# A gated cross-attention and feed-forward block on one core: softmax row sums by VectorE from a second exponential, and transposed inverses in place of denominator matmuls

## The chip, the cores and the metric

The kernel runs on one core of one Trainium2 chip. The metric is the device time of the program in microseconds (us). Before the change three runs gave a median of 188.98 us (188.95, 188.98 and 191.12).

## What is computed

The reference is one layer with two gated branches. `x` has 2 x 1024 rows of 256, the context 2 x 64 rows of 256, there are 16 heads of 16 columns, and all is float32:

```python
q, k, v = heads(_layernorm(x) @ Wq + bq), heads(ctx @ Wk + bk), heads(ctx @ Wv + bv)
scores  = einsum('bhqd,bhkd->bhqk', q, k) / sqrt(16) + mask * -1e9
out     = einsum('bhqk,bhkd->bhqd', softmax(scores), v)
x = x + tanh(g_xattn) * (merge(out) @ Wo + bo)
h = qat_lora_linear(_layernorm(x), W_fc, b_fc, A_fc, B_fc)      # fake-quantised W (8 bits) plus a rank-16 branch
x = x + tanh(g_ffn) * qat_lora_linear(gelu(h), W_proj, b_proj, A_proj, B_proj)
```

What matters here is the softmax: each row of 64 exponentials is divided by its sum, once for each of the 16 heads and each of the 2048 rows.

## The kernel before

**Tiling.** The 2048 rows are worked in 4 chunks of 512 rows (c = 0 to 3). The texts count them from 0, so the change, "from chunk 2 on", touches c = 1, 2 and 3. Heads come in 8 units u of two heads: a unit's scores are 128 query rows (partitions) by 4 row tiles x 2 heads x 64 keys, that is a tile of 128x512. Units 0 to 3 make half m = 0 of the model width, units 4 to 7 half m = 1.

**One chunk.** TensorE makes the scores (L1022). VectorE adds the mask and moves them into `shifted` (L698) and takes the row maxima (L704). GpSimd subtracts the maxima in place (L320). TensorE transposes `shifted` into a PSUM bank, keys on the partitions (`transpose_shifted`, L1033), and ScalarE takes the exponential out of the bank into `probsT` (`exponentials`, L435). For each half m TensorE then multiplies `probsT` by a matrix of ones, which gives every row's denominator already in the layout of the output (`denominators`, L1042), and by the values (`weighted_values`, L1049). The division is a guess and one Newton step: ScalarE takes Ln and Exp(-x) (`guess_inverse`, L440 and L444), VectorE does three 128x512 operations (`normalise`, L710 to L716) and leaves the transposed attention output `oT`. TensorE projects it (`project`, L1059, in two halves m that add up in PSUM), VectorE adds it to `x` (L724), and a second layer norm follows on VectorE (L633, L639, L645) and GpSimd (L284, L288). TensorE transposes the result (L897), and the feed-forward half `up` (L1083, L1087, L1096) runs with Gelu and a high and low split on ScalarE (L514, L519) and VectorE (L744).

**What is laid beside it.** The second feed-forward product of the chunk before, `down` (L1105, four tiles t of two halves with 8 matmuls each), runs in the attention part of the next chunk. Its low-rank branch needs a small turn for each tile: ScalarE copies 32 columns out (`copy_t2`, L448), TensorE transposes them (`turn_t2`, L1113), ScalarE and VectorE split them (`t2_high` L454, `t2_low` L750), TensorE adds the last product (`finish_down`, L1121), and VectorE adds the tile to `x` (`gated_ffn`, L757). Chunk c + 1's first layer norm is made there too: statistics on VectorE (L633), the inverse deviation on GpSimd (`inverse_deviation`, `mean_offsets`), the scaling on ScalarE (`normalise_input`, L429), transposes (L897), copies (L405) and queries (L906).

**Order.** Every engine's order of instructions is written out by hand. An engine works strictly down its own list and waits on semaphores. `bank_sequence` fixes which PSUM bank each result goes to. ScalarE loads a table of functions twice a chunk (L571 ahead of Gelu, L622 ahead of Exp).

## Time and profile before

| | before |
|---|---|
| median of 3 runs | 188.98 us |
| the profiled execution's own time | 189.93 us |
| its span, first to last instruction | 188.2 us |
| TensorE (PE) busy | 174.0 us, 92% |
| VectorE (DVE) busy | 132.2 us, 70% |
| ScalarE (ACT) busy | 122.8 us, 65% |
| GpSimd (POOL) busy | 81.3 us, 43% |

The time of the profiled execution is 1.73 us more than its span, and 0.95 us above the median of the three runs. Busy shares are means over the span; stages of a chunk differ, and the rows further down show them in time.

### The profile page before, as it was taken

To read this page: it belongs to the slowest core of one execution; us is meant where nothing else is said; L and a number is where in the kernel's file an instruction comes from. 1 tells how busy PE (TensorE), PEld (TensorE's weight loads), DVE (VectorE), ACT (ScalarE), POOL (GpSimd) and SP (SyncE) were. 2 spreads that over 40 slices of the span, in tenths; PEclk is the share of its full clock that TensorE was granted. 3 is DMA by queue.
4 is the path that set the end of the run, shared out by engine and by line. 5 is a ranking of instruction groups with operands and counts; after the bars stand their busy time and mean duration, and the time that the engine had idled before them with its cause. 6 is when DMAs were issued, how large, how long until landed. Compare 5 with 4: busy or idle time off the path is not lost.

```text
span 188.2 us, 3388 instructions
## 1 busy us (share of the span) xinstructions
PE 174.0 (92%) x1239; PEld 130.3 (69%) x1239; DVE 132.2 (70%) x281; ACT 122.8 (65%) x219; POOL 81.3 (43%) x110
## 2 busy tenths in 40 slices
PE   6899889899969999999999989999999999889991
PEld 5476535657749936977789648867799369666991
DVE  2759999963789749755999287756996387835424
ACT  2372679778999776463798875354997851369631
POOL 3529888579460763265262603390626102600000
PEclk9999999999999999999999999999999999999999
DMA  5899000000500000001000000000000000000003
GB/s 164 238 335 323 12 0 5 2 0 2 201 26 0 0 3 28 28 28 31 0 2 3 0 28 30 2 28 30 3 0 0 0 31 28 30 28 0 3 0 111
DMA packets 10026, 8.38 MB, mean 45 GB/s; under 512 B 3181, under 2 KB 9738, under 8 KB 10010
## 3 DMA queue, kind: packets, MB, share of 16 engines
q1 hardware_dynamic: 9554, 8.03, 13.4%
q8 instruction: 10, 0.16, 0.4%
q10 hardware_dynamic: 456, 0.14, 0.3%
q14 instruction: 6, 0.05, 0.1%
HBM read 6.07 MB, written 2.10 MB: 43 GB/s over the span
## 4 chain that ended last, share of the span: by engine, by line
PE 56%; DVE 23%; ACT 7%; DMA 4%; issue 4%; POOL 2%; SPq 1%; DVEq 0%; POOLq 0%
PE ps L1105 15%; PE ps L1083 8%; PE ps L1087 7%; PE ps L906 5%; DMA wfc_sb<-in_L_ffn_W_fc 4%; PE ps L1033 4%; PE ps L1059 4%; PE ps L1022 3%; PE ps L1096 3%; DVE shifted L698 3%; DVE row_max L704 3%; DVE ps L710 2%; DVE oT L712 2%; PE ps L897 2%; DVE stats L633 2%
## 5 line engine op out<-in xcount | busy, mean ns | idle before, releaser
L320 POOL TENSOR_TENSOR shifted<-shifted,row_max 128x512 f32<-128x512 f32 x32 | 32.8, 1045 | 32.9 <-DVE row_max L704 32.9
L1105 PE MATMUL ps<-wprojT,h_hi 128*128 128x288 f32 x128 | 36.3, 309 | 0.0
L1105 PE MATMUL ps<-wprojT,h_lo 128*128 128x288 f32 x128 | 34.6, 295 | 0.0
L744 DVE TENSOR_TENSOR h_lo<-ps,h_hi 128x512 fp32r<-128x512 f32 x32 | 22.1, 691 | 8.6 <-ACT h_hi L519 8.6
L514 ACT ACTIVATE ps<-ps,bias_cols,wscale 128x512 f32<-128x512 f32 x32 | 23.9, 747 | 5.2 <-PE ps L1096 5.2
L435 ACT ACTIVATE probsT<-ps 128x512 f32<-128x512 f32 x32 | 18.3, 597 | 9.3 <-PE ps L1033 9.1
L1105 PEld LDWEIGHTS ps<-wprojT,h_hi 128*128 128x128 f32 x128 | 24.1, 188 | 0.3
L1105 PEld LDWEIGHTS ps<-wprojT,h_lo 128*128 128x128 f32 x128 | 24.1, 188 | 0.3
L1083 PE MATMUL ps<-x2T_hi,wfcT 128*128 128x512 f32 x64 | 21.1, 420 | 0.7 <-DVE h_lo L744 0.6
L698 DVE TENSOR_TENSOR shifted<-ps,mask_neg 128x512 f32<-128x512 f32 x32 | 20.6, 682 | 0.1
L704 DVE TENSOR_REDUCE row_max<-shifted 128x8 f32<-128x512 f32 x32 | 20.4, 676 | 0.0
L1033 PEld LDWEIGHTS ps<-ident,shifted 128*128 128x128 f32 x128 | 14.3, 140 | 8.6 <-issue 5.0
L1033 PE MATMUL ps<-ident,shifted 128*128 128x128 f32 x128 | 18.6, 278 | 1.4 <-ACT probsT L435 0.8
L519 ACT ACTIVATE h_hi<-ps 128x512 fp32r<-128x512 f32 x32 | 19.2, 599 | 1.0
L1087 PE MATMUL ps<-x2T_lo,wfcT 128*128 128x512 f32 x64 | 19.8, 400 | 0.0
L750 DVE TENSOR_TENSOR t<-ps,t 64x128 fp32r<-64x128 f32 x16 | 4.7, 295 | 21.1 <-ACT t L454 20.8
L284 POOL TENSOR_TENSOR var_eps<-moments,epsilon 128x2 f32<-128x2 f32 (+1 forms) x13 | 2.6, 198 | 35.8 <-DVE moments L639 35.8
L1059 PE MATMUL ps<-wo_sb,oT 128*128 128x256 f32 x64 | 15.5, 385 | 0.2
L1083 PEld LDWEIGHTS ps<-x2T_hi,wfcT 128*128 128x128 f32 x64 | 11.0, 188 | 5.6 <-DVE h_lo L744 2.4
L906 PE MATMUL ps<-xnT,wq_sb 128*128 128x512 f32 x28 | 13.4, 600 | 0.7 <-ACT xnT L405 0.7
L1087 PEld LDWEIGHTS ps<-x2T_lo,wfcT 128*128 128x128 f32 x64 | 11.8, 188 | 2.9
L448 ACT ACTIVATE t_rows<-ps,lora_gain 128x128 f32<-128x128 f32 x16 | 5.9, 367 | 11.9 <-PE ps L1105 11.9
(142 smaller groups left out, 322.1 us busy)
## 6 DMA issues: line engine op xcount, KB each, us to landing
wfc_sb<-in_L_ffn_W_fc SPq DMA_DIRECT2D x2, 512.0 KB, 7.6
wproj_sb<-in_L_ffn_W_proj SPq DMA_DIRECT2D x1, 1024.0 KB, 8.3
wproj_sb<-in_x SPq DMA_DIRECT2D x2, 512.0 KB, 5.0
out<-x_front SPq DMA_DIRECT2D x8, 128.0 KB, 1.7
out<-wproj_sb SPq DMA_DIRECT2D x8, 128.0 KB, 1.7
x_front<-in_x SPq DMA_DIRECT2D x2, 256.0 KB, 3.5
x_front<-in_x SPq DMA_DIRECT2D x1, 512.0 KB, 6.6
wk_sb<-in_L_xattn_Wk SPq DMA_DIRECT2D x1, 256.0 KB, 6.5
```

The lines of the kernel that those rows point to most:

```text
L320: nc.gpsimd.tensor_tensor(scores, scores, row_max[:, u].unsqueeze(2).broadcast_to([P, HH, KC]), ALU.subtract)\
L514: nc.scalar.activation(bank(key), bank(key), ACT.Gelu, bias=bfc_cols[:, f:f + 1], scale=wscale[:, 0:1])\
L519: nc.scalar.activation(h_hi[:, f], bank(("up", c, f)), ACT.Copy).then_inc(h_hi_ready, 1)
L698: nc.vector.tensor_tensor(shifted[:, u], bank(key).rearrange("p (t j k) -> p t j k", t=T, j=2), mask_neg[:, tiles].unsqueeze(2).broadcast_ ...
L704: nc.vector.tensor_reduce(row_max[:, u], shifted[:, u].rearrange("p t j k -> p (t j) k"), AX_X, ALU.max)\
L744: nc.vector.tensor_tensor(h_lo[:, f], bank(key), h_hi[:, f].bitcast(F32), ALU.subtract)\
L906: last = nc.tensor.matmul(dst, wq_sb[:, k, m * P:(m + 1) * P], xnT[:, k], start=(k == 0), stop=(k == KD - 1))
L1033: last = nc.tensor.transpose(dst[:, t * P:(t + 1) * P], shifted[:, u, t].rearrange("p j k -> p (j k)"), ident[:])
L1059: last = nc.tensor.matmul(dst[:, t % 2 * D:(t % 2 + 1) * D], oT[:, m, t * P:(t + 1) * P], wo_sb[:, m], start=(m == 0 and t % 2 == 0), stop ...
L1083: nc.tensor.matmul(dst, wfcT[:, k, f * P:(f + 1) * P], x2T_hi[:, k], start=(k == 0), stop=False)
L1087: nc.tensor.matmul(bank(("up", c, f)), wfcT[:, k, f * P:(f + 1) * P], x2T_lo[:, k], start=False, stop=False)
L1105: last = nc.tensor.matmul(dst[:, 0:DOWN], h[:, f, t * P:(t + 1) * P], wprojT[:, f], start=(f == 0 and n == 0), stop=(f == FC - 1 and n == ...
```

## The change

For c = 1, 2 and 3 the denominators are no longer made on TensorE. For each unit ScalarE takes a second exponential, of `shifted` in SBUF in place, after the transpose has read it (`exponentials_by_rows`). VectorE sums it along the keys (`row_sums`, a reduction of 128x512 to 128x8), and for each half m takes the reciprocals of 32 sums a partition (`inverse_sums`). GpSimd spreads them to 128x512 (`spread_inverse`), TensorE transposes the four 128x128 blocks into the bank that the denominators had (`inverse_rows`), ScalarE copies the bank out (`inverse_out`), and `normalise` is one multiplication on VectorE. `guess_inverse` and two of the three operations of `normalise` go. Chunk 0 keeps the old way.

```diff
+            def spread_inverse(c, m):
+                pool.wait_ge(inverse_ready, nth(c - 1, KD, m))
+                nc.gpsimd.tensor_scalar(inv_rows[:, m].rearrange("p t (h d) -> p t h d", d=DH),
+                                        inv_sum[:, :, m * HH:(m + 1) * HH].unsqueeze(3).broadcast_to([P, T, HH, DH]),
+                                        1.0, 0.0, ALU.mult, ALU.add).then_inc(inverse_spread, 1)
...
+                if c:
+                    spread_inverse(c, 0)
                 if 0 < c < LAST:
                     inverse_deviation(0, slice(0, T), c + 3)
                     mean_offsets(c + 1)
+                if c:
+                    spread_inverse(c, 1)
...
+            def exponentials_by_rows(c, u):
+                wait_full(act, ("shiftT", c, u))
+                nc.scalar.activation(shifted[:, u], shifted[:, u], ACT.Exp).then_inc(probs_ready, 1)
...
+            def inverse_out(c, m):
                 key = ("den", c, m)
                 wait_full(act, key)
+                nc.scalar.activation((den_ln, den_guess)[m][:], bank(key), ACT.Copy).then_inc(freed(key), 1)
...
+            def row_sums(c, u):
+                dve.wait_ge(probs_ready, nth(c - 1, UNITS, u))
+                nc.vector.tensor_reduce(row_sum[:, :, 2 * u:2 * u + 2], shifted[:, u], AX_X, ALU.add)\
+                    .then_inc(sums_ready, 1)
+
+            def inverse_sums(c, m):
+                heads = slice(m * HH, (m + 1) * HH)
+                dve.wait_ge(sums_ready, nth(c - 1, UNITS, m * PAIRS + PAIRS - 1))
+                nc.vector.reciprocal(inv_sum[:, :, heads], row_sum[:, :, heads]).then_inc(inverse_ready, 1)
+
+            def normalise(c, m):
+                den, o = ("den", c, m), ("o", c, m)
+                wait_read(dve, den)
+                wait_full(dve, o)
+                nc.vector.tensor_tensor(oT[:, m], bank(o), (den_ln, den_guess)[m][:], ALU.mult).then_inc(freed(o), 1)
...
+            def inverse_rows(c, m):
+                pe.wait_ge(inverse_spread, nth(c - 1, KD, m))
                 key = ("den", c, m)
+                dst = claim(key)
+                for t in range(T):
+                    last = nc.tensor.transpose(dst[:, t * P:(t + 1) * P], inv_rows[:, m, t], ident[:])
+                done(last, key)
```

The orders of all engines in the attention part move with it. On TensorE:

```diff
                 transpose_shifted(c, 2)
+                down(c - 1, 1, 1)
                 transpose_shifted(c, 3)
-                down(c - 1, 1, 1)
+                turn_t2(c - 1, 0)
                 transpose_shifted(c, 4)
-                turn_t2(c - 1, 0)
+                down(c - 1, 2, 0)
                 transpose_shifted(c, 5)
-                denominators(c, 0)
+                turn_t2(c - 1, 1)
+                weighted_values(c, 0)
                 transpose_shifted(c, 6)
-                weighted_values(c, 0)
                 transpose_shifted(c, 7)
+                inverse_rows(c, 0)
...
             def attention_body(c):
                 attention_start(c)
-                denominators(c, 1)
+                down(c - 1, 2, 1)
                 weighted_values(c, 1)
-                finish_down(c - 1, 1)
                 for pair in range(2):
                     project(c, 0, pair)
-                down(c - 1, 2, 0)
+                finish_down(c - 1, 1)
+                inverse_rows(c, 1)
+                down(c - 1, 3, 0)
+                down(c - 1, 3, 1)
                 for pair in range(2):
                     project(c, 1, pair)
+                turn_t2(c - 1, 2)
                 transpose_normed("xT", 0, c + 1, range(T))
-                down(c - 1, 2, 1)
-                down(c - 1, 3, 0)
-                turn_t2(c - 1, 2)
-                down(c - 1, 3, 1)
+                turn_t2(c - 1, 3)
                 finish_down(c - 1, 2)
                 queries(c + 1, 0)
-                turn_t2(c - 1, 3)
```

The banks move too: transposes of `shifted` rotate over three banks where they had two, and `down` tiles 0 to 2 may be open at once.

**TensorE, attention part of c = 2.** Before, from the transposes of unit 4 to the first projection (L1033 transposes of `shifted`, L1113 `turn_t2`, L1042 denominators, L1049 values, L1121 `finish_down`, L1059 projection):

```order
L1033 MATMUL ps<-ident,shifted 128x128 x4
L1113 MATMUL ps<-ident,t_rows 128x128
L1033 MATMUL ps<-ident,shifted 128x128 x4
L1042 MATMUL ps<-probsT,pair_ones 32x512 x4
L1033 MATMUL ps<-ident,shifted 128x128 x4
L1049 MATMUL ps<-probsT,v_blocks 32x512 x4
L1033 MATMUL ps<-ident,shifted 128x128 x4
L1121 MATMUL ps<-bprojT,t 128x256
L1113 MATMUL ps<-ident,t_rows 128x128
```

Now, from the transpose of unit 5 on (L1105 transposes of `shifted`, L1195 `turn_t2`, L1131 values, L1114 the transposed inverses, L1203 `finish_down`, L1187 `down`):

```order
L1105 MATMUL ps<-ident,shifted 128x128 x4
L1195 MATMUL ps<-ident,t_rows 128x128
L1131 MATMUL ps<-probsT,v_blocks 32x512 x4
L1105 MATMUL ps<-ident,shifted 128x128 x8
L1114 MATMUL ps<-ident,inv_rows 128x128 x4
L1203 MATMUL ps<-bprojT,t 128x256
L1187 MATMUL ps<-wprojT,h_hi 128x288
```

The turn of `down` tile 1, which stood behind the transposes of all eight units, stands ahead of the values and of the transposes of units 6 and 7.

**ScalarE, attention part of c = 2.** Before, from the third exponential on (L435 exponentials out of the bank, L448 `copy_t2`, L440 and L444 the guess, L454 `t2_high`, L571 the table load):

```order
L435 ACTIVATE probsT<-ps 128x512 x3
L448 ACTIVATE t_rows<-ps,lora_gain 128x128
L440 ACTIVATE den_ln<-ps 128x512
L444 ACTIVATE den_guess<-den_ln 128x512
L454 ACTIVATE t<-ps 128x128
L435 ACTIVATE probsT<-ps 128x512 x2
L454 ACTIVATE t<-ps 128x128
L440 ACTIVATE den_ln<-ps 128x512
L444 ACTIVATE den_guess<-den_ln 128x512
L571 ACT_TABLE_LOAD
```

Now, from the second exponentials of units 2 and 3 on (L462 the second exponential in SBUF, L458 the first one out of the bank, L480 `copy_t2`, L486 `t2_high`, L467 the copy of the inverses, L611 the table load):

```order
L462 ACTIVATE shifted<-shifted 128x512 x2
L486 ACTIVATE t<-ps 128x128
L458 ACTIVATE probsT<-ps 128x512
L480 ACTIVATE t_rows<-ps,lora_gain 128x128
L458 ACTIVATE probsT<-ps 128x512
L462 ACTIVATE shifted<-shifted 128x512
L458 ACTIVATE probsT<-ps 128x512
L462 ACTIVATE shifted<-shifted 128x512 x3
L467 ACTIVATE den_ln<-ps 128x512
L486 ACTIVATE t<-ps 128x128
L467 ACTIVATE den_guess<-ps 128x512
L611 ACT_TABLE_LOAD
```

Eight second exponentials have come in, the copy for `turn_t2` of tile 1 stands behind four of them and the exponential of unit 5, and the table load stands behind the copy of the second inverses.

**VectorE, attention part of c = 2.** Before, from the row maxima of units 4 to 7 to the end of the first `normalise` (L704 maxima, L633 statistics of the next chunk, L750 `t2_low`, L710 to L716 `normalise`):

```order
L704 TENSOR_REDUCE row_max<-shifted 128x8 x4
L633 BN_STATS stats<-wproj_sb 128x6 x2
L750 TENSOR_TENSOR t<-ps,t 64x128
L710 TENSOR_TENSOR ps<-ps,den_guess 128x512
L712 SCALAR_TENSOR_TENSOR oT<-ps,den_guess 128x512
L716 SCALAR_TENSOR_TENSOR oT<-ps,oT 128x512
```

Now the same stretch (L744 maxima, L761 row sums, L767 reciprocals, L673 statistics, L806 `t2_low`, L679 moments, L773 `normalise`):

```order
L744 TENSOR_REDUCE row_max<-shifted 128x8 x4
L761 TENSOR_REDUCE row_sum<-shifted 128x4x2 x4
L767 RECIPROCAL inv_sum<-row_sum 128x4x8
L673 BN_STATS stats<-wproj_sb 128x6 x2
L806 TENSOR_TENSOR t<-ps,t 64x128
L761 TENSOR_REDUCE row_sum<-shifted 128x4x2 x2
L673 BN_STATS stats<-wproj_sb 128x6 x2
L761 TENSOR_REDUCE row_sum<-shifted 128x4x2
L679 BN_AGGR moments<-stats 128x2 x4
L761 TENSOR_REDUCE row_sum<-shifted 128x4x2
L767 RECIPROCAL inv_sum<-row_sum 128x4x8
L773 TENSOR_TENSOR oT<-ps,den_ln 128x512
```

The first `normalise` now stands behind all eight row sums, both reciprocals and the whole statistics of the next chunk.

## Rows read from the trace of the kernel before

**Rows 1.** The page, part 1: busy time, share of the span, instructions.

```profile
PE 174.0 (92%) x1239; PEld 130.3 (69%) x1239; DVE 132.2 (70%) x281; ACT 122.8 (65%) x219; POOL 81.3 (43%) x110
```

**Rows 2.** Busy time by stretch: length, PE, PEld, DVE, ACT, POOL busy, clock, DMA.

```profile
100.87:126.02 25.15, 24.39 (x161) 17.80 (x160) 17.54 (x43) 15.96 (x32) 11.01 (x15) 1.00 0.05 17
140.98:162.75 21.77, 20.24 (x146) 15.44 (x143) 14.94 (x34) 12.18 (x24) 7.17 (x10) 1.00 0.04 13
```

**Rows 3.** The chain that ended last: start us, us, engine, tensor, line, count.

```profile
103.98 1.06 PE ps L1105 x8
...
105.04 0.44 PE ps L1033 x4
...
106.03 1.04 PE ps L1042 x8
...
121.47 1.73 PE ps L906 x4
...
155.22 0.88 PE ps L1059 x4
```

**Rows 4.** Timeline, PE, c = 2 and 3: start us, us, line, operation, shapes, count.

```profile
112.15 1.90 PE L1059 MATMUL ps<-wo_sb,oT 128*128 128x256 f32 x8
115.19 1.99 PE L1059 MATMUL ps<-wo_sb,oT 128*128 128x256 f32 x8
...
155.06 1.89 PE L1059 MATMUL ps<-wo_sb,oT 128*128 128x256 f32 x8
```

**Rows 5.** Timeline, ScalarE, attention part of c = 2.

```profile
101.86 1.09 ACT L435 ACTIVATE probsT<-ps 128x512 f32<-128x512 f32 x2
103.58 0.60 ACT L435 ACTIVATE probsT<-ps 128x512 f32<-128x512 f32 x1 [0.63 <-PE ps L1033]
104.07 0.36 ACT L448 ACTIVATE t_rows<-ps,lora_gain 128x128 f32<-128x128 f32 x1
104.32 0.60 ACT L435 ACTIVATE probsT<-ps 128x512 f32<-128x512 f32 x1
...
108.25 0.26 ACT L454 ACTIVATE t<-ps 128x128 fp32r<-128x128 f32 x1
108.41 0.59 ACT L435 ACTIVATE probsT<-ps 128x512 f32<-128x512 f32 x1
...
114.96 2.08 ACT L429 ACTIVATE normed<-wproj_sb,mean_off,rstd 128x256 f32<-128x256 f32 x4 [1.39 <-POOL mean_off L297]
```

**Rows 6.** Instructions by line and shape: count, busy us, mean ns, idle before.

```profile
L444 ACT ACTIVATE den_guess<-den_ln 128x512 f32<-128x512 f32 x8 | 5.0, 630 | 0.3
...
L338 POOL TENSOR_SCALAR ctx_twice<-ctxT 128x512 f32<-128x512 f32 x1 | 0.6, 627 | 0.0
...
L675 DVE RECIPROCAL wscale_inv<-wscale 128x1 f32<-128x1 f32 x2 | 0.3, 164 | 0.1
```

**Rows 7.** Timeline, VectorE, attention part of c = 2.

```profile
101.79 2.46 DVE L704 TENSOR_REDUCE row_max<-shifted 128x8 f32<-128x512 f32 x4
...
108.87 0.70 DVE L710 TENSOR_TENSOR ps<-ps,den_guess 128x512 f32<-128x512 f32 x1
...
111.85 0.75 DVE L633 BATCH_NORM_STATS2 stats<-wproj_sb 128x6 f32<-128x256 f32 x2
112.64 0.38 DVE L639 BATCH_NORM_AGGREGATE moments<-stats 128x2 f32<-128x6 f32 x4
...
120.64 0.29 DVE L750 TENSOR_TENSOR t<-ps,t 64x128 fp32r<-64x128 f32 x1 [0.94 <-ACT t L454]
120.97 1.38 DVE L645 TENSOR_SCALAR normed<-wproj_sb,moments,rstd 128x256 f32<-128x256 f32 x4
```

**Rows 8.** Timeline, GpSimd, attention part of c = 2.

```profile
113.37 1.02 POOL L288 TENSOR_TENSOR rstd<-var_eps,minus_half 128x4 f32<-128x4 f32 x1
...
120.07 0.70 POOL L288 TENSOR_TENSOR rstd<-var_eps,minus_half 128x2 f32<-128x2 f32 x1
```

**Rows 9.** The stretch at the very end, columns as in Rows 2.

```profile
183.00:188.20 5.20, 1.38 (x8) 0.81 (x6) 2.29 (x6) 0.81 (x3) 0.00 (x0) 0.95 0.29 101
```

More of the change, by code:

```diff
@@ L21, with ring @@
 EXP_AND_LN = "natural_log_exp_and_others"
-SHIFT_BANKS = (5, 6)
-DOWN_BANKS = (7, 4, 5, 6)
-INPUT_BANKS = (7, 4)
-UP_BANKS = (7, 4, 5, 6, 7, 4, 5, 6)
+FIRST_SHIFT_BANKS = (5, 6)
+RING = (7, 4, 5, 6)
+def ring(c):
+    return tuple(RING[(i + c) % 4] for i in range(4))
 def bank_sequence(chunks):
@@ L42, in bank_sequence @@
-    order += [(("wmaxT", 0), 4)] + values(0, 0) + values(0, 1)
+    order += scores(0, 0) + [(("q", 0, 1), 5), ("v", 4)] + scores(0, 1) + [("aT", 7)]
+    order += [(("shiftT", 0, u), FIRST_SHIFT_BANKS[u % 2]) for u in range(8)]
+    order += [(("wmaxT", 0), 4)]
+    for m in range(2):
+        order += [(("den", 0, m), 2 * m), (("o", 0, m), 2 * m + 1)]
     order += [(("wmaxT", 1), 4), (("wfcT", 0), 5), (("wfcT", 1), 6)]
     for c in range(chunks):
-        if c:
-            order += shifts(c, range(8)) + values(c, 0) + values(c, 1)
-            order += [(("down", c - 1, t), DOWN_BANKS[t]) for t in range(4)]
-        order += [(("proj", c, pair), pair) for pair in range(2)]
-        if c + 1 < chunks:
-            order += [(("xT", c + 1, k), INPUT_BANKS[k]) for k in range(2)] + [(("q", c + 1, m), 2 + m) for m in range(2)]
+        more = c + 1 < chunks
+        if c == 0:
+            proj, inputs, queries = (0, 1), (7, 4), (2, 3)
+        else:
+            r = ring(c - 1)
+            proj, inputs, queries = (2, 3), (r[1], r[3]), (0, 1)
+            order += [(("down", c - 1, t), (r[0], r[1], 1)[t]) for t in range(3)]
+            order += [(("shiftT", c, u), (r[2], r[3], 0)[u % 3]) for u in range(8)]
+            order += [(("den", c, 0), 2), (("o", c, 0), 3), (("den", c, 1), r[2]), (("o", c, 1), 0)]
+            order += [(("down", c - 1, 3), r[0])]
+        order += [(("proj", c, pair), proj[pair]) for pair in range(2)]
+        if more:
+            order += [(("xT", c + 1, k), inputs[k]) for k in range(2)] + [(("q", c + 1, m), queries[m]) for m in range(2)]
@@ L51, in bank_sequence @@
         if c == 0:
             order += [(("bfcT", 0), 5), (("bfcT", 1), 6)]
-        order += [(("x2T", c, k), k) for k in range(2)] + [(("up", c, f), UP_BANKS[f]) for f in range(2)]
-        order += [(("lora1", c), 5 if c + 1 < chunks else 2)] + [(("up", c, f), UP_BANKS[f]) for f in range(2, 8)]
-        if c + 1 < chunks:
+        order += [(("x2T", c, k), proj[k]) for k in range(2)] + ups(c, range(2))
+        order += [(("lora1", c), ring(c)[2] if more else 0)] + ups(c, range(2, 8))
+        if more:
@@ L556, in attention_start @@
                 exponentials(c, 2)
+                exponentials_by_rows(c, 0)
+                copy_t2(c - 1, 0)
+                exponentials(c, 3)
+                exponentials_by_rows(c, 1)
+                exponentials(c, 4)
+                exponentials_by_rows(c, 2)
                 if c == 1:
@@ L795, in attention_first @@
                 layernorm_moments(0, range(T), 3)
-                normalise(0, 1)
+                normalise_first(1)
                 low_a()
@@ L807, in attention_body @@
                 attention_start(c)
+                for u in range(PAIRS):
+                    row_sums(c, u)
+                inverse_sums(c, 0)
                 dve.wait_ge(x_loaded[c + 1], 16)
```

89 lines of the change are left out of this document (54 added, 35 removed).

## The prediction

> **What bounds the kernel now.** I read the page's busy shares first, then the busy time by stretch, then the chain that ended last, then each engine's timeline through the attention part of c = 2. PE is the bound: 92% of the span [rows 1]. The stretch of c = 2 from the first transpose of `shifted` (100.87) to the first `up` matmul (126.02) lasts 25.15 us with PE busy for 24.39; the same part of c = 3, where there is no next chunk to prepare, lasts 21.77 with 20.24 busy [rows 2]. c = 1 repeats c = 2, and c = 3 runs 40.11 us behind c = 2. So the kernel waits for little here: at most 0.76 us in a body chunk and 1.53 in the last one can be won from waits. VectorE and ScalarE have air, but only on average: 16 to 18 us of 25 are busy in c = 2, and what counts is when their results come.
>
> **What leaves PE.** Denominators take 1.04 us for one half m, four transposes 0.44 [rows 3]. Two halves give 2 x (1.04 - 0.44) = 1.2 us less PE work a chunk, 3.6 in all. Only if nothing else becomes late is this a gain.
>
> **Slots of the new work.** By E I mean the exponentials out of a bank, by R the second ones in SBUF. Two E in a row take 1.09 us where one lasts 0.60, so one occupies ScalarE for 0.50; a `copy_t2` occupies 0.25 (104.07 to 104.32) and a `t2_high` 0.16 (108.25 to 108.41) [rows 5]. The trace has no R, but the same function and shape from SBUF: 0.630 us against 0.60 for E [rows 5, 6]. I take a slot of 0.52. Its bounds are 0.40 (clearly under every 128x512 ScalarE row) and 0.63 (no overlap with its neighbour). A row sum reads the 128x512 that a row maximum reads: four in 2.46 us, slot 0.59 [rows 7]. A reciprocal of 32 values a partition: 0.164 for one value [rows 6], I take 0.2. The spread is a broadcasting 128x512 `TENSOR_SCALAR` of GpSimd, 0.63 [rows 6]; the one `normalise` operation left is 0.70 [rows 7]. A result is seen by the next engine about 0.05 later.
>
> **c = 2 walked through.** PE's first part keeps its times; then ScalarE and PE hold each other.
> - E0, E1 at 101.86, E2 at 103.58 behind transpose 2 as before [rows 5]. R0 104.08, `copy_t2` 0 at 104.60. PE now does a `down` half (1.06 [rows 3]) before transpose 3, which is ready at 105.05: E3 105.09, R1 105.59, E4 106.11, R2 106.61, R3 107.13, `t2_high` 107.65, E5 107.81, and only then `copy_t2` 1, 108.31 to 108.67.
> - PE has transpose 4, a `down` half and transpose 5 done at 107.1 and stands at `turn_t2` 1, ahead of the values. **First new wait: 107.1 to 108.7, 1.6 us.** Queued behind it: values 0 (to 109.85), transposes 6 and 7 (110.34, 110.78), which ScalarE waits for.
> - ScalarE, idle from 108.6: E6 110.38, R4 110.88, E7 111.40, R5 111.90, R6 112.42, R7 112.94 to 113.57.
> - VectorE has sums 4 at once, sum 5 from 112.6, two statistics (0.75), sum 6, the moments (0.38), sum 7, the reciprocal: 112.6 + 0.59 + 0.7 + 0.6 + 0.4 + 0.65 + 0.25 = 115.8 [rows 6, 7]. `normalise` 0 to 116.5. PE, done with `down` 2 and values 1 by 113.6, waits. **Second new wait: 113.6 to 116.55, 2.9 us**; the projection of half 0 started at 112.15 before [rows 4].
> - Projection to 118.3 (2 x 0.88 [rows 3]), `finish_down` 1, inverses 1 to 118.9 (GpSimd's spread, behind its 1.02 us power and three small operations [rows 8], is there by 117.5). ScalarE copies them out to 119.55, VectorE normalises to 120.3; PE covers this with both halves of `down` 3, to 121.0. Projection of half 1 starts at 121.0, before at 115.19 [rows 4].
> - ScalarE's table load, which was hidden, stands behind that copy: 119.55 + 1.28 = 120.85, then the four `normalise_input`, 2.08 us [rows 5], to 122.93, `copy_t2` 2 to 123.2. Before they began at 114.96. PE, done at 122.75, turns tile 2, transposes (0.87), waits for both copies and `copy_t2` 3 until 125.65, then has queries (1.73 [rows 3]) until 127.65.
> - The second layer norm: from the start of the half-1 projection to the end of GpSimd's second power were 5.58 us (115.19 to 120.77) and half of the four `normed` operations makes 6.3 [rows 4, 7, 8]. The 0.94 us wait for `t2_high` there [rows 7] is gone. Ready at 121.0 + 6.3 = 127.3, so PE is later, at 127.65. From there transposes 0.87, queries 1.73 and one small matmul: 2.7. **`up` starts at 130.35 in place of 126.02: +4.3.**
>
> **The sum.** c = 2: +4.3. c = 1 also has the copy of `bprojT` among its R, some 0.3 earlier than all that follows: +4.6. c = 3 has no statistics in VectorE's list: R7 ends at 153.7, sum, reciprocal, `normalise` to 155.35, projection to 157.15, inverses to 157.7, copy to 158.35, `normalise` to 159.1. The projection of half 1 starts at 159.1 in place of 155.06 [rows 4], and the layer norm behind it bounds `up`: +4.05. `up` keeps its operations, so nothing is won back. Total +13.0. Against the profiled execution, 189.93 + 13.0 = 202.9; that execution is 0.95 above the median of the three runs, so the median should go from 188.98 to 202.0.
>
> Removed and counted at nothing: Ln, Exp(-x) and two VectorE operations of each half. Their place is taken by more R and sums than they were. The new bank rotation costs nothing: each bank is read well before its next claim in the times above.
>
> **Bounds.** With R at 0.40 four of them come 0.5 us earlier at the turn and eight 1.0 at the end, but VectorE's list behind sum 5 stays: 0.7 us a chunk less, 200. With 0.63 the sum grows by about 0.9 a chunk, 205.
>
> **Rivals.**
> - *The turn does not hold PE* (copies come sooner than I walk them). Then R5 ends at 110.9 and VectorE's list gives `normalise` 0 at 114.85 and the projection at 114.9, 2.75 late: 8 us in all, 197. For it: the wait depends on 1.6 us of ScalarE's list only. Against it: every slot in it has a row. 0.13.
> - *Not slower: the second exponentials hide.* ScalarE's own list from 101.86 to R7 without any wait is 8 x 0.50 + 8 x 0.52 + 0.66 = 8.8, to 110.7; with the last sum, reciprocal and `normalise` the projection of half 0 starts at 112.45, that of half 1 at 112.45 + 1.76 + 0.13 + 0.44 + 2.12 = 116.9, and the layer norm gives `up` at 116.9 + 6.3 + 2.7 = 125.9, 0.1 early. In c = 3 it would still be about 1 late. 189.8 in all. It decides at a start of the half-1 projection of 117.0 in c = 2; I have 121.0. Against it: E6 cannot run before transpose 6, which lies behind the turn, and VectorE's statistics lie between the sums. 0.08.
> - *Faster: PE's work decides alone.* Stretches become 24.39 - 1.2 and 20.24 - 1.2 [rows 2], 2 x 1.95 + 2.7 = 6.6 less: 182.4. It needs also the layer norm to be shorter than 6.3, for which no row speaks. 0.06.
> - *TensorE's clock falls* in the new waits. In both stretches it is 1.00 [rows 2]; at the very end, with PE busy for 1.38 of 5.20 us, it reads 0.95 [rows 9]. At half speed the 4.6 us of PE work between the turn and the projection would double: up to 4.6 more a chunk, 216. PE stays over 80% busy in my timetable. 0.03. The Trainium skill (TensorE: Matmul & The Clock Gate, "HAM oscillation — how this bites in real kernels") says that gaps between groups of matmuls can put the array back to its low clock again and again; by that rule this rival would be the outcome, and at the end of the program the trace agrees that a mostly idle PE loses clock.
>
> **How the numbers follow.** The forecast, 199 to 205 by its bounds, gets 0.66; the turn rival 0.13; the clock and other lateness that I don't see (over 206) 0.07; hidden 0.08; faster 0.06. The range 195 to 206 holds the first two, 0.79. Two per cent (3.8 us) is about what a measurement of this kernel tells from no change. Slower by more: 0.66 + 0.13 + 0.07 = 0.86, within: 0.08, faster: 0.06.
>
> **What the profile would show.** PE idle ahead of `turn_t2` 1, released by ScalarE's `t_rows` copy, about 1.6 us; ScalarE idle about 1.7 us ahead of E6; PE idle about 2.9 us ahead of the first projection, released by VectorE's `oT`, in c = 3 about 2; the projection of half 1 5.8 us later than before within c = 2; `normed` on ScalarE directly behind the table load. I would be wrong if R took much under 0.5 us, if sums did not follow their R in order, or if PE reached the first projection near its old place. A stretch of c = 2 near 29.5 us and of c = 3 near 25.8 bears the sum out.

## The result and the profile after

| | before | after |
|---|---|---|
| median | 189.19 us (4 runs, 188.95 to 191.12) | 209.28 us (4 runs, 208.62 to 211.1) |
| ratio to before | | 1.105, 95% interval 1.095 to 1.115 |
| profiled execution: time, span | 189.93, 188.2 us | 209.2, 207.5 us |
| mean granted clock of TensorE over the span | 0.99 to 1.00 | 0.96 to 0.98 |

Slower, as forecast, but by 20.1 us where 13.0 were forecast: 209.28 lies outside 195 to 206. Medians, lowest and highest times and clocks are here and below of all runs of a kernel, while the ratios leave out runs more than 1.5% above that kernel's fastest, which are runs at a lower clock. The page of the kernel after, part 1 (compare [rows 1]), the clock line of part 2, and the two new groups of part 5:

```profile
PE 176.8 (85%) x1215; PEld 135.3 (65%) x1215; DVE 142.0 (68%) x299; ACT 130.7 (63%) x237; POOL 84.9 (41%) x116
...
PEclk9789999999879997999999999999999999999998
...
L761 DVE TENSOR_REDUCE row_sum<-shifted 128x8 f32<-128x512 f32 x24 | 16.0, 680 | 12.7 <-ACT shifted L462 12.6
...
L462 ACT ACTIVATE shifted<-shifted 128x512 f32<-128x512 f32 x24 | 14.2, 626 | 0.0
```

VectorE and ScalarE gain 9.8 and 7.9 us of work; no engine but PE passes 70%. PE is idle for 30.7 us of its span (207.5 - 176.8) where it was for 14.2. The row sums stand 12.7 us waiting for their exponentials. And five digits of the clock line, in three places, have dropped under 9 in the first half.

Busy time by stretch, columns as in [rows 2]; first the two stretches of attention (c = 2 and 3), first transpose of `shifted` to first `up` matmul, then whole chunks 1, 2 and 3 from one load of the Exp table to the next or to the end:

```profile
110.23:140.41 30.18, 23.74 (x153) 18.11 (x152) 20.67 (x49) 18.57 (x38) 12.07 (x17) 1.00 0.04 14
155.34:182.05 26.71, 20.38 (x138) 15.98 (x136) 18.20 (x40) 14.93 (x30) 8.37 (x12) 1.00 0.03 11
```
```profile
62.60:109.93 47.33, 40.73 (x283) 32.12 (x282) 33.59 (x70) 30.49 (x57) 20.31 (x24) 0.96 0.04 12
109.93:155.06 45.13, 38.69 (x278) 30.27 (x277) 33.48 (x70) 30.21 (x55) 17.85 (x22) 1.00 0.04 13
155.06:207.50 52.44, 41.69 (x255) 33.64 (x253) 29.27 (x60) 28.36 (x55) 9.63 (x12) 0.99 0.06 21
```

The stretches are 30.18 and 26.71 us, forecast were 29.5 and 25.8. The chunks of before, cut the same way, are

```profile
60.24:100.57 40.33, 39.67 (x290) 30.45 (x289) 30.34 (x64) 27.86 (x51) 19.06 (x22) 1.00 0.04 14
100.57:140.68 40.11, 39.35 (x286) 29.98 (x285) 30.34 (x64) 27.59 (x49) 16.59 (x20) 1.00 0.05 15
140.68:188.20 47.52, 41.59 (x263) 33.10 (x261) 26.04 (x54) 25.63 (x49) 8.43 (x10) 0.99 0.07 23
```

so c = 1 grew by 7.0 us, c = 2 by 5.0, c = 3 by 4.9, and chunk 0, which keeps the old way, by 2.4 (62.60 against 60.24). The step that was forecast for the three chunks is 4.6, 4.3 and 4.05. c = 1 repeats c = 2 but for the clock: 0.96 against 1.00.

**The clock.** Five short stretches of after, of 1 us each, columns as in [rows 2], the clock third from the end:

```profile
55.00:56.00 1.00, 0.20 (x5) 0.23 (x9) 0.99 (x2) 1.00 (x2) 0.84 (x1) 1.00 0.00 0
57.00:58.00 1.00, 1.00 (x17) 0.78 (x12) 0.90 (x2) 0.97 (x2) 0.12 (x1) 0.50 0.00 0
78.00:79.00 1.00, 0.00 (x0) 0.00 (x0) 0.93 (x3) 0.00 (x0) 1.00 (x2) 1.00 0.00 0
80.00:81.00 1.00, 1.00 (x3) 0.74 (x3) 0.00 (x0) 0.00 (x0) 0.00 (x0) 0.50 0.38 131
82.00:83.00 1.00, 1.00 (x6) 0.91 (x5) 0.19 (x1) 0.00 (x0) 0.00 (x0) 0.50 0.00 0
```

PE stands still from 76.2 to 79.3 in c = 1, starts, and the clock then reads 0.50 (1.2 GHz in place of 2.4) for about 3.4 us. It reads 0.50 for as long at 8 to 12 and 56 to 60 us too, both in chunk 0, where PE's waits before are much shorter (0.59 and 1.46 us), and for the last 1.3 us, after PE's work is done. "A fall" below is such a stretch. TensorE's timeline shows what that does to the half-0 projection (the last bracket is the wait before it) in c = 1, and the same instructions in c = 2 at full clock:

```profile
79.28 3.21 PE L1141 MATMUL ps<-wo_sb,oT 128*128 128x256 f32 x8 [3.10 <-DVE oT L773]
...
85.46 1.89 PE L1141 MATMUL ps<-wo_sb,oT 128*128 128x256 f32 x8
...
118.05 0.33 PE L1195 MATMUL ps<-ident,t_rows 128*128 128x128 f32 x1 [1.42 <-ACT t_rows L480]
...
126.11 1.99 PE L1141 MATMUL ps<-wo_sb,oT 128*128 128x256 f32 x8 [3.09 <-DVE oT L773]
...
130.63 1.89 PE L1141 MATMUL ps<-wo_sb,oT 128*128 128x256 f32 x8
...
135.52 0.33 PE L1195 MATMUL ps<-ident,t_rows 128*128 128x128 f32 x1 [1.33 <-ACT t_rows L480]
...
170.33 1.99 PE L1141 MATMUL ps<-wo_sb,oT 128*128 128x256 f32 x8 [2.47 <-DVE oT L773]
```

From projection to projection it is 6.18 us in c = 1 and 4.52 in c = 2: one fall costs 1.66 us there. The wait of 3.1 us is in both chunks; a fall followed it in one of them.

The engines behind the two forecast waits, in c = 2: first ScalarE (compare [rows 5]), then VectorE (compare [rows 7]). In this chunk a time less 9.36 is one in the frame of the kernel before, since the Exp table load starts at 109.93 here and at 100.57 there.

```profile
117.61 0.39 ACT L480 ACTIVATE t_rows<-ps,lora_gain 128x128 f32<-128x128 f32 x1
120.01 0.60 ACT L458 ACTIVATE probsT<-ps 128x512 f32<-128x512 f32 x1 [2.00 <-PE ps L1105]
...
121.50 1.67 ACT L462 ACTIVATE shifted<-shifted 128x512 f32<-128x512 f32 x3
...
128.70 0.60 ACT L467 ACTIVATE den_guess<-ps 128x512 f32<-128x512 f32 x1 [4.88 <-PE ps L1114]
129.32 1.28 ACT L611 ACT_TABLE_LOAD   x1
130.62 2.07 ACT L452 ACTIVATE normed<-wproj_sb,mean_off,rstd 128x256 f32<-128x256 f32 x4
```
```profile
121.16 0.69 DVE L761 TENSOR_REDUCE row_sum<-shifted 128x8 f32<-128x512 f32 x1 [1.96 <-ACT shifted L462]
122.16 0.69 DVE L761 TENSOR_REDUCE row_sum<-shifted 128x8 f32<-128x512 f32 x1 [0.32 <-ACT shifted L462]
122.77 0.74 DVE L673 BATCH_NORM_STATS2 stats<-wproj_sb 128x6 f32<-128x256 f32 x2
...
124.98 0.35 DVE L767 RECIPROCAL inv_sum<-row_sum 128x32 f32<-128x32 f32 x1
125.37 0.69 DVE L773 TENSOR_TENSOR oT<-ps,den_ln 128x512 f32<-128x512 f32 x1
```

PE stands at the turn until ScalarE's copy behind E5 ends; transposes 6 and 7 are queued behind the turn; ScalarE is idle 2.0 us before E6; the row sums 4 to 7 follow; PE waits again, for `oT`. Released at 108.69 in the frame of before (forecast 108.7), E6 at 110.65 (110.38), `normalise` 0 at 116.01 (115.8), projections at 116.75 (116.55) and 121.27 (121.0).

### The profile page after: what moved, and what is told of

The parts are those of the page before. It is cut to its first block, busy times and chain, and to the rows that moved or that the text cites. A ratio compares the mean times of both kernels' runs of the same rounds, so it can differ in the third digit from the quotient of the medians.

```text
span 207.5 us, 3385 instructions
## 1 busy us (share of the span) xinstructions
PE 176.8 (85%) x1215; PEld 135.3 (65%) x1215; DVE 142.0 (68%) x299; ACT 130.7 (63%) x237; POOL 84.9 (41%) x116
## 4 chain that ended last, share of the span: by engine, by line
PE 53%; DVE 19%; ACT 18%; issue 4%; DMA 3%; POOL 2%; SPq 0%; DVEq 0%; POOLq 0%
PE ps L1187 10%; PE ps L1165 7%; PE ps L1169 6%; PE ps L978 4%; PE ps L1141 4%; ACT probsT L458 4%; ACT shifted L462 4%; PE ps L1105 4%; PE ps L1094 4%; DMA wk_sb<-in_L_xattn_Wk 3%; PE ps L1178 3%; DVE row_sum L761 3%; DVE shifted L738 2%; DVE row_max L744 2%; ACT normed L452 2%
## 5 line engine op out<-in xcount | busy, mean ns | idle before, releaser
L1187 PE MATMUL ps<-wprojT,h_hi 128*128 128x288 f32 x128 | 36.0, 306 | 0.0
L1187 PE MATMUL ps<-wprojT,h_lo 128*128 128x288 f32 x128 | 34.6, 295 | 0.0
L458 ACT ACTIVATE probsT<-ps 128x512 f32<-128x512 f32 x32 | 18.5, 597 | 13.1 <-PE ps L1105 12.6
L761 DVE TENSOR_REDUCE row_sum<-shifted 128x8 f32<-128x512 f32 x24 | 16.0, 680 | 12.7 <-ACT shifted L462 12.6
L1141 PE MATMUL ps<-wo_sb,oT 128*128 128x256 f32 x64 | 16.9, 410 | 9.1 <-DVE oT L773 9.0
L1187 PEld LDWEIGHTS ps<-wprojT,h_hi 128*128 128x128 f32 x128 | 24.2, 189 | 0.2
L1187 PEld LDWEIGHTS ps<-wprojT,h_lo 128*128 128x128 f32 x128 | 24.1, 188 | 0.2
L1165 PE MATMUL ps<-x2T_hi,wfcT 128*128 128x512 f32 x64 | 21.6, 428 | 0.7 <-DVE h_lo L800 0.6
L1141 PEld LDWEIGHTS ps<-wo_sb,oT 128*128 128x128 f32 x64 | 12.2, 200 | 13.9 <-DVE oT L773 12.0
L744 DVE TENSOR_REDUCE row_max<-shifted 128x8 f32<-128x512 f32 x32 | 20.4, 676 | 0.0
L1169 PE MATMUL ps<-x2T_lo,wfcT 128*128 128x512 f32 x64 | 20.1, 406 | 0.0
L1105 PE MATMUL ps<-ident,shifted 128*128 128x128 f32 x128 | 18.6, 276 | 1.1 <-ACT probsT L458 0.8
L1105 PEld LDWEIGHTS ps<-ident,shifted 128*128 128x128 f32 x128 | 14.4, 140 | 5.8 <-issue 5.0
L462 ACT ACTIVATE shifted<-shifted 128x512 f32<-128x512 f32 x24 | 14.2, 626 | 0.0
```

Of the source, the lines that this page charges most:

```text
L458: nc.scalar.activation(probsT[:, u // PAIRS, u % PAIRS], bank(key), ACT.Exp).then_inc(freed(key), 1)
L462: nc.scalar.activation(shifted[:, u], shifted[:, u], ACT.Exp).then_inc(probs_ready, 1)
L744: nc.vector.tensor_reduce(row_max[:, u], shifted[:, u].rearrange("p t j k -> p (t j) k"), AX_X, ALU.max)\
L761: nc.vector.tensor_reduce(row_sum[:, :, 2 * u:2 * u + 2], shifted[:, u], AX_X, ALU.add)\
L1105: last = nc.tensor.transpose(dst[:, t * P:(t + 1) * P], shifted[:, u, t].rearrange("p j k -> p (j k)"), ident[:])
L1141: last = nc.tensor.matmul(dst[:, t % 2 * D:(t % 2 + 1) * D], oT[:, m, t * P:(t + 1) * P], wo_sb[:, m], start=(m == 0 and t % 2 == 0), stop ...
```

## The experiments

Each was timed in rounds beside the kernel before. "Full-clock time" below is a rough correction: the time less (1 - clock) times the span, averaged over the runs of a kernel. It takes off too much where PE would have stood idle anyway. It is 203.0 for the kernel after and 189.5 for before.

**1. Which wait costs what: the turn.**

```diff
                 transpose_shifted(c, 5)
-                turn_t2(c - 1, 1)
                 weighted_values(c, 0)
...
                 finish_down(c - 1, 0)
+                turn_t2(c - 1, 1)
```

> One edit on the changed kernel: turn_t2 of down tile 1 goes back behind the transposes of units 6 and 7 and the first inverses. If the ping-pong at the turn is real (TensorE waits 1.42 us for the copy in c = 2 and 3, 1.70 in c = 1, and ScalarE then 2.0 us for the transpose of unit 6), the exponential of unit 6 starts about 1.6 us earlier and the first projection too: 1.6 x 3 = 5 us less, 204.3. If VectorE's list behind the sums sets the projection whatever ScalarE does, less than 1 us is won, 208.5 or more. If the time was lost to TensorE's clock alone, nothing follows from this edit beyond 1 us.

Measured: 203.38 us (200.37 to 204.09), ratio 1.062 (1.052 to 1.072), clock 0.971 in the profiled execution. 5.9 us less than after; 4.4 by full-clock time (198.6). The wait at the turn is gone in each chunk, and the one before the half-0 projection of c = 2 falls from 3.09 to 2.37, while a new one of 0.38 stands ahead of the transposed inverses:

```profile
114.22 0.66 PE L1114 MATMUL ps<-ident,inv_rows 128*128 128x128 f32 x4 [0.38 <-POOL inv_rows L338]
...
119.54 1.78 PE L1141 MATMUL ps<-wo_sb,oT 128*128 128x256 f32 x7 [2.37 <-DVE oT L773]
```

(The second row is cut by the end of its view, one matmul short.) Counted from each chunk's Exp table load, the half-0 projection starts 1.60, 1.76 and 1.74 us earlier than in after for c = 1, 2 and 3, 5.1 us in all. The first of the forecast's two waits, and its price of 1.6 us a chunk, are shown.

**2. VectorE's statistics between the sums.** On top of 1 (GpSimd's second spread also moves ahead of its inverse deviation):

```diff
                 row_sums(c, 5)
-                layernorm_stats(0, c + 1, (2, 3))
                 row_sums(c, 6)
-                layernorm_moments(0, range(T), 2 * c + 3)
                 row_sums(c, 7)
...
                 t2_low(c - 1, 1)
+                layernorm_stats(0, c + 1, (2, 3))
+                layernorm_moments(0, range(T), 2 * c + 3)
                 gated_ffn(c - 1, 1)
```

> The edit of turn_late, and for c = 1 and 2 the second pair of statistics and the moments of the next chunk go behind the first normalise on VectorE, both spreads ahead of the inverse deviation on GpSimd. If VectorE's list binds the first projection, it starts another 1.3 us earlier in c = 1 and 2: 201.7. If ScalarE's list binds, as turn_late would then show with its row sums waiting, no more than 0.5 us is won against turn_late.

Measured: 199.68 us (198.12 to 202.63), ratio 1.049 (1.042 to 1.056), clock 0.989. The projection of half 0 in c = 2, which waited 2.37 us in experiment 1, waits less:

```profile
116.38 1.99 PE L1140 MATMUL ps<-wo_sb,oT 128*128 128x256 f32 x8 [1.48 <-DVE oT L772]
```

3.7 us less than in 1, where 2.6 were expected. By full-clock time the step is only 198.6 to 197.8, and by the rows the half-0 projection starts 0.9 us earlier in c = 1 and in c = 2, where 1.3 were expected. The larger part of the 3.7 is clock: one fall ahead of the end in the profiled execution, where experiment 1 had three.

**3. The table load.**

```diff
-                inverse_out(c, 1)
                 act.preload_act_table(ACT.Gelu)
+                inverse_out(c, 1)
```

> One edit on the changed kernel: the Gelu table is loaded ahead of the copy of the second inverses, in time in which ScalarE waits 4.9 us for TensorE. normalise_input starts 1.28 us earlier in c = 1 and 2. If the chain table, normed, transposes, copies, queries sets the start of up there, the second layer norm takes over after about 0.6 us: 1.2 us less in all, 208.0. If the layer norm already binds, no difference, 209.2.

Measured: 212.44 us (210.53 to 214.2), ratio 1.116, clock 0.967: a miss, and of the sign too: 208.0 was expected, or 209.2 if the load held nothing. The queries of c = 2 start 5.07 us behind the half-1 projection here and 5.18 in after, so the load held 0.1 us of anything. PE now waits 0.35 us there for VectorE's `t2_low`, which stands behind the layer norm:

```profile
134.11 0.36 PE L1203 MATMUL ps<-bprojT,t 128*128 128x256 f32 x1 [0.35 <-DVE t L806]
```

The full-clock time is 203.9 against 203.0, the rest is clock: this profiled execution has four falls, all in chunks 1 to 3. In the forecast the load stood on the path; I had not asked what would be late next without it.

**4 and 5. The clock.** Idle matmuls, whose results nobody reads, in the waits of PE. In `fill` they stand ahead of the turn of tile 1 and the half-0 projection; `fill_all` has them also ahead of the turn of tile 3:

```diff
+            def fill_wait(key, after, count):
+                wait_read(pe, after)
+                twice = ident_bf[:].unsqueeze(1).broadcast_to([P, 2, P])
+                for _ in range(count):
+                    nc.tensor.matmul(bank(key)[:, 0:256], ident_bf[:], twice, start=True, stop=True)
...
+                fill_wait(("den", c, 0), ("scores", c, 1, 2), 10)
                 turn_t2(c - 1, 1)
...
                 weighted_values(c, 1)
+                fill_wait(("den", c, 1), ("shiftT", c, 6), 22 if c < LAST else 17)
                 for pair in range(2):
...
+                fill_wait(("den", c, 1), ("den", c, 1), 12)
                 turn_t2(c - 1, 3)
```

> The changed kernel with idle matmuls (bf16, 128x256, results never read) in TensorE's two new waits: 10 ahead of the turn of tile 1, 22 ahead of the first projection (17 in c = 3). They leave every wait as it is and only keep TensorE busy. If the missing 6 us of the forecast are its clock, which read 0.50 for about 3.4 us from 80 us on in c = 1 right behind such a wait, that fall goes, 1.7 us less, and the time lies near 207 (the two falls in chunk 0 lie elsewhere and may stay). If the clock is no cause, 209 to 210. If the whole loss were clock and not waiting, the time would fall under 200.

> The changed kernel with idle matmuls (results not used) in three waits of PE per chunk: ahead of the turn of tile 1 (10), ahead of the half-0 projection (22, in c = 3 17) and ahead of the turn of tile 3 (12). Theory (about 6 us of the changed kernel's time is TensorE at half speed behind its waits): the granted clock of the whole span is 0.99 or more in every run and the time 204 to 206 us. Rival (the falls come with this program's load, not with its waits): clock 0.96 to 0.98 as in the changed kernel, 208 to 211 us.

Measured: `fill` 208.02 us (205.47 to 211.14), ratio 1.086 (1.078 to 1.095), clocks of its four runs 0.975 to 0.995, with falls elsewhere (18 to 22, 134 to 138 and 181 to 186 in the profiled one). `fill_all` **204.43 us** (204.15 to 206.89), ratio 1.080 (1.070 to 1.090), clocks 0.992 to 0.998, and no fall but 0.3 us at the end. Its chunks, columns as above:

```profile
59.34:104.93 45.59, 43.92 (x326) 34.92 (x325) 33.56 (x70) 30.44 (x56) 20.30 (x24) 1.00 0.04 13
104.93:150.06 45.13, 43.63 (x322) 34.46 (x321) 33.47 (x70) 30.17 (x56) 17.82 (x22) 1.00 0.04 13
150.06:202.40 52.34, 44.73 (x282) 36.17 (x280) 29.26 (x60) 28.32 (x55) 9.60 (x12) 0.99 0.06 21
```

c = 2 lasts 45.13 us as in after, to the hundredth: the added matmuls change nothing where the clock was full already. c = 1 lasts 45.59 in place of 47.33. So this is the changed kernel at full clock, and 4.9 us of the 20.1 are the clock. Against before, chunks 1 to 3 are 5.26, 5.02 and 4.82 us longer at full clock: 15.1, forecast 13.0. Filling two waits was not enough; `fill` alone would have left the question open.

Where the clock was lost is a second question. Of the 5.1 us between the two profiled executions (207.5 and 202.4) 3.26 lie in chunk 0 (62.60 against 59.34), 1.74 in c = 1, nothing in c = 2 and 0.10 in c = 3. Nothing was filled in chunk 0. So that the filled waits kept the clock up is shown by this pair for the 1.7 us of c = 1 alone; that the two falls of chunk 0 are missing too is not explained by the fills.

**6 and 7. The added work alone.** Both are the kernel before, denominators and all, with work whose results nobody reads: `scalar_load` the eight second exponentials per chunk at about the places of the change, `both_loads` also the eight row sums:

```diff
                 exponentials(c, 7)
+                exponentials_by_rows(c, 5)
+                exponentials_by_rows(c, 6)
+                exponentials_by_rows(c, 7)
                 t2_high(c - 1, 1)
...
                 t2_low(c - 1, 0)
+                for u in range(PAIRS, UNITS):
+                    row_sums(c, u)
                 normalise(c, 0)
```

> The kernel before, with denominators, plus the eight second exponentials of each chunk from c = 1 on, at about the places where the changed kernel has them; their results are not read, so this is pure added work for ScalarE (5.0 us a chunk). Theory (order and hand-offs cost, not ScalarE's time as such): in c = 2 `Ln` of half 1 starts about 1.8 us late behind R4 to R7, `t2_high` 1 about 2.9 us late and `finish_down` 1 with it, the half-1 projection about 1.0 us late; `up` about 1.0 us late in each of three chunks: 192 to 193 us at full clock, and the waits are short, so the clock mostly stays: at most 1 us more. Rival (the second exponentials alone fill ScalarE and set the time): most of the change's 15 us would appear here, 200 us or more. Rival (hidden): 189.5.

> The kernel before, with denominators, plus the eight second exponentials and the eight row sums of each chunk from c = 1 on; the sums of units 4 to 7 stand ahead of `normalise` 0 on VectorE as in the changed kernel, and nothing reads them: added work only (ScalarE 5.0, VectorE 4.7 us a chunk). Theory: `normalise` 0 stands behind sum 7 and so behind R7 (112.6 in the times of before, c = 2), it ends at 115.4 in place of 111.1, `normalise` 1 at 119.4 in place of 115.1, and the half-1 projection starts 4 us late: +4 a chunk, 201 to 203 us at full clock, with a wait of PE of 2 us or more at `finish_down` 1 or the half-0 projection and some clock lost to it (0 to 6 us more): so VectorE's queue behind ScalarE's last R does the harm, without the transposed inverses, the new place of the turn or the new bank rotation. Rival (the harm is in the new PE order, turn and inverse transposes, as the walk also says for 1.6 us of it): below 196.

Measured beside before at 190.17: `scalar_load` 194.04 us, ratio 1.022 (1.013 to 1.031), full-clock time 193.2, just above the 192 to 193 expected; `both_loads` 206.83 us, ratio 1.086 (1.075 to 1.098), clocks 0.966 to 0.983, full-clock time 201.2, within the 201 to 203 expected. TensorE's timeline of `both_loads` in c = 2:

```profile
121.14 0.36 PE L1147 MATMUL ps<-bprojT,t 128*128 128x256 f32 x1 [3.41 <-DVE t L768]
```

This wait, at `finish_down` 1, is behind VectorE's list again: sums 4 to 7, three operations of `normalise`, gated rows, `t2_low`. ScalarE's second exponentials alone lengthen c = 2 by 1.25 us (41.36 between its Exp table loads against 40.11), in two waits of PE of 0.64 and 0.60, a little over the 1.0 I expected; with VectorE's sums queued behind the last of them, ahead of `normalise`, c = 2 grows by 4.4 (149.84 - 105.30 = 44.54 against 40.11). So a loss of 16.7 us arises without transposed inverses, without the new banks and without the new place of the turn. It is no share of the 20.1: the wait lies elsewhere in PE's list here, and `normalise` is still three operations.

**8 and 9. All work kept, order changed.** `rewoven`: the turn late as in 1; statistics and moments ahead of sums 4 to 7; second inverses transposed ahead of the half-0 projection; half-1 projection ahead of `down` 3; the table early. `rewoven_stats` moves the second statistics and the moments behind `normalise` 0, and GpSimd's second spread ahead of its inverse deviation. The core of the first, then that of the second:

```diff
                 weighted_values(c, 1)
+                inverse_rows(c, 1)
                 for pair in range(2):
...
                 finish_down(c - 1, 1)
-                inverse_rows(c, 1)
-                down(c - 1, 3, 0)
-                down(c - 1, 3, 1)
+                turn_t2(c - 1, 2)
                 for pair in range(2):
                     project(c, 1, pair)
-                turn_t2(c - 1, 2)
+                down(c - 1, 3, 0)
+                down(c - 1, 3, 1)
```
```diff
-                layernorm_stats(0, c + 1, (2, 3))
-                layernorm_moments(0, range(T), 2 * c + 3)
                 row_sums(c, 4)
...
                 normalise(c, 0)
+                layernorm_stats(0, c + 1, (2, 3))
+                layernorm_moments(0, range(T), 2 * c + 3)
```

> The changed kernel in another order, all work kept: the turn of tile 1 behind the values; VectorE has all four statistics and the moments ahead of sums 4 to 7, and `normalise` 1 ahead of the second gated rows; the Gelu table is loaded ahead of the copy of the second inverses; `copy_t2` 2 ahead of `normalise_input`; PE transposes the second inverses ahead of the half-0 projection and has the half-1 projection ahead of `down` 3. Walked in the times of before for c = 2: half-0 projection at about 114.5, half-1 projection at 116.5 (before 115.19), `up` at 125.5 to 126 (before 126.02); c = 3 about 1.3 late. Theory (the waits made by the order are the cost, not the amount of work): 190 to 193 us at full clock, up to 2 us more where the clock falls. Rival (the amount of ScalarE and VectorE work is too much in any order): no better than 198, as with the turn and the statistics moved alone (199.7).

> As the rewoven order (turn late, second inverses transposed ahead of the half-0 projection, half-1 projection ahead of `down` 3, Gelu table early), but with statistics of tiles 2 and 3 and the moments behind `normalise` 0 on VectorE, and GpSimd's second spread ahead of its power. The rewoven order measured 198.0 with a wait of 1.9 us of PE ahead of the second inverse transposes, behind VectorE's unbroken list from the statistics to the second reciprocal. Theory (what holds PE is VectorE's list between sum 3 and the second reciprocal): this wait is about 1.0, the half-1 projection 1.0 us earlier than in the rewoven order, and the time 193 to 196 us (191 to 193 at full clock). Rival (it is ScalarE's last R alone): the wait stays at 1.7 or more and the time at 197 to 199.

Measured: `rewoven` 198.01 us (196.68 to 199.52), ratio 1.043, full-clock time 195.0, above the 190 to 193 that I expected and at the 198 of the rival (too much work in any order); `rewoven_stats` **195.19 us** (194.17 to 196.79), ratio 1.033 (1.027 to 1.040), under that rival's 198 and within 193 to 196, though its full-clock time, 194.0, is above the 191 to 193 expected. What held `rewoven`, in its timelines of VectorE and PE:

```profile
112.58 2.43 DVE L761 TENSOR_REDUCE row_sum<-shifted 128x8 f32<-128x512 f32 x4
115.05 0.35 DVE L767 RECIPROCAL inv_sum<-row_sum 128x32 f32<-128x32 f32 x1
```
```profile
116.16 0.66 PE L1114 MATMUL ps<-ident,inv_rows 128*128 128x128 f32 x4 [1.91 <-POOL inv_rows L338]
```

I had left the last hop out: reciprocal, then GpSimd's 0.62 us spread, then the transposes. In `rewoven_stats` this wait is 1.46 us, between the 1.0 and the 1.7 of the two theories; sums 5 to 7 still wait for the second exponentials there and then run at 0.59 each. Order, with the falls of the clock, gives back 14.1 of 20.1 us. What is left stands, by these rows, behind a chain that no order I tried removed: last transpose, R7, sum, reciprocal, spread, transposes, copy, `normalise`.

**10 and 11. Half 0 only.** The kernel before with the new way for units 0 to 3 alone; half 1 keeps denominators. `half0_low` then has VectorE's `t2_low` 0 directly behind the reciprocal (and `t2_low` 1 ahead of the moments, the gated rows last):

```diff
                 transpose_shifted(c, 5)
-                denominators(c, 0)
...
                 finish_down(c - 1, 0)
+                inverse_rows(c)
                 turn_t2(c - 1, 1)
```
```diff
                 inverse_sums(c)
+                t2_low(c - 1, 0)
                 layernorm_stats(0, c + 1, (0, 1))
-                t2_low(c - 1, 0)
                 layernorm_stats(0, c + 1, (2, 3))
```

> The kernel before with the new way for half 0 only, from c = 1 on: second exponentials, row sums, reciprocal, spread and transposed inverses for units 0 to 3; half 1 keeps denominators, `Ln` and `Exp`. All four statistics and the moments stand ahead of `normalise` 0. Walked in the times of before for c = 2: sum 3 and reciprocal end at 108.9, spread at 109.6, PE transposes the inverses behind `finish_down` 0 at about 109.7, copied by ScalarE at 110.2, `normalise` 0 at 110.7 to 111.4; half-0 projection at about 111.55 (before 112.15); `normalise` 1 done at 114.4, half-1 projection at 114.5 (before 115.19). PE has 0.6 us less work a chunk and no new wait over 0.5 us. Theory (the rows of half 0 lie early enough that the new way costs nothing there; the harm comes from half 1, whose second exponentials come last): 187 to 189 us against 189.5, the clock as before. Rival (the second exponentials delay E6, E7 and `Ln` 1, so the chain through half 1 gets longer): +0.5 to +1 a chunk, 191 to 193.

> As half0 (the new way for half 0 only), with VectorE's list changed: `t2_low` 0 directly behind the reciprocal instead of behind two statistics, `t2_low` 1 directly behind `normalise` 0, the moments behind that. Half0 measured 191.6 with a new wait of PE of 1.35 us at `finish_down` 0, which stands ahead of the inverse transposes and which `t2_low` 0 (VectorE, at 109.6) releases. Theory (that wait is the whole loss, made by my order and not by the second exponentials): the wait is about 0.3 us, the half-0 projection at 111.7 and the half-1 projection at 114.5 in the times of before (before 112.15 and 115.19), and the time 187.5 to 188.8 against 189.2. Rival (the second exponentials themselves delay `Ln` 1 and the half-1 chain): half-1 projection at 115.3 or later and 189.5 to 191.5.

Measured: `half0` 191.63 us beside 189.05, ratio 1.012 (1.009 to 1.015), not the 187 to 189 expected but in the rival's 191 to 193, with a new wait that I had walked past:

```profile
110.05 0.36 PE L1177 MATMUL ps<-bprojT,t 128*128 128x256 f32 x1 [1.35 <-DVE t L791]
```

`half0_low` 190.3 us beside 189.44, ratio 1.0045 (1.0008 to 1.0082). Its wait there:

```profile
112.84 0.36 PE L1177 MATMUL ps<-bprojT,t 128*128 128x256 f32 x1 [0.75 <-DVE t L791]
...
118.69 1.89 PE L1115 MATMUL ps<-wo_sb,oT 128*128 128x256 f32 x8
```

0.75 us, not the 0.3 expected, and the half-1 projection at 115.40 in the frame of before (its Exp table load of c = 2 is at 103.86, before's at 100.57), where it was 115.19 and I expected 114.5. (That execution, at 193.71 us, lost time to two falls of the clock in chunk 0; c = 2 lies at full clock.) The time and the projection are those of the rival (189.5 to 191.5, 115.3 or later), though not by its mechanism alone: the exponential of unit 7 ends at 109.4 in the frame of before, not later than the 109.8 there, but the denominators of half 1, which stand behind `finish_down` 0 and the inverses in PE's list, start at 110.54 against 109.88. The wait was most of the loss of `half0`, and what is left eats the 0.6 us of PE work saved. No version beats before.

## Why the prediction was wrong

- **The first new wait of PE** (turn, 107.1 to 108.7): right. 1.42 us by the row, end at 108.69, forecast 1.6 and 108.7. Experiment 1 confirms its price. The rival in which the turn does not hold PE falls.
- **Slots of ScalarE's second exponentials (0.52):** right; three in a row take 1.67 us, so 0.52 each. **Reciprocal:** taken as 0.2 from a 1-value row of 0.164 [rows 6], measured 0.35 for 32 values.
- **The second new wait** (2.9 us): 3.09 by the row in c = 2, and in c = 3 2.47 where I said about 2. The work behind the first wait brought E6 0.27 us later than I walked it, and the reciprocal adds 0.15; by the half-1 projection it is 0.27. In c = 3 the half-1 projection starts at 159.92 in the frame of before (174.30 - 14.38), forecast 159.1.
- **The table load on the path:** the load stands where I said, with `normed` directly behind it, but experiment 3 shows that moving it away gains 0.1 us at most.
- **The sum of the waits:** forecast 13.0, measured 15.1 at full clock (`fill_all`). The profiled execution of `fill_all` took 204.15 us against my 202.9; chunk 0 was 0.9 us shorter in it than in before (59.34 against 60.24). The mechanism was right and this term was 2.1 us too small. In c = 2 it is 0.72 (5.02 against 4.3): 0.27 are there at the half-1 projection, and by the time `normed` begins it is 0.41 (130.62 - 9.36 = 121.26, forecast 120.85).
- **The step that failed is TensorE's clock, which the sum put at nothing and the rivals at 0.03.** The clock cost 4.9 us; at full clock the time is 204.43 (`fill_all`), inside the range. I argued that the clock reads 1.00 in both stretches of before and that PE stays over 80% busy in my timetable. My own sum gives less, (24.39 - 1.2) / 29.45 = 79% and (20.24 - 1.2) / 25.8 = 74%, and PE turned out 79 and 76% busy in the two stretches. And c = 1, where the clock fell, is 86% busy over the whole chunk: a high mean does not speak for the clock, since the fall there came behind a single long wait. The rows that I had showed a kernel with no wait of such a length, and [rows 9] showed the only place with long ones, where the clock fell. I had also priced the rival wrongly, as half speed between two waits in every chunk (216 us). A fall lasts about 3.4 us, costs 1.7, and comes with some waits and not with others: over four runs at 0.959 to 0.975 the falls come to 4.9 us. The Trainium skill (TensorE: Matmul & The Clock Gate, "HAM oscillation — how this bites in real kernels") says that idle gaps of the array can bring its low clock back again and again; the trace agrees in kind, though c = 2 of after shows a 3.1 us wait with no fall behind it.
- **Hidden or faster** (0.08 and 0.06): experiment 6 shows how far hiding goes. ScalarE's work alone costs 3.9 us, a fifth of the loss.

What stays open is how much of the 4.9 us belongs to the waits that the change made. For them speaks a count over the thirteen profiled executions. In chunks 1 to 3, the end of the program aside, seven kernels have waits of PE of 1.4 us and more, and these show 12 falls: after 1, `turn_late` 3, `turn_stats` 1, `table_early` 4, `both_loads` 2, `rewoven` 1, `rewoven_stats` none. The other six have no wait over 1.35 us there; `fill` shows 2 falls, and before, `scalar_load`, `half0`, `half0_low` and `fill_all` none. Against them speaks chunk 0, which keeps its way of working in every kernel: two falls in after, two in `half0_low`, one in `fill`, none in the other ten. TensorE has the wait of 1.46 us ahead of the scores at about 55 us in kernels with a fall there (after, `half0_low`) and in kernels without (before, `fill_all`), so the wait alone does not decide. What does was not tried. In the profiled execution of after two of the three falls lie in chunk 0, so only the third can be charged to the new waits there; of its other three runs no trace shows where they fell.
